# Wide attention: P is multiplied with the tile itself, then with the value-output weights

## What was changed

`v_pe` and its copies go. For each sequence b of a tile, `weigh_pe` multiplies the tile's 64 rows of that sequence with the shares of 64 queries and all heads, in four 64x64 parts of the array, into the two score banks; ScalarE copies one bank and VectorE the other into `PX`. The first weighing stands ahead of the transposes of the tile behind it and the second behind them. `o_pe`, a step later than the old `va_pe`, multiplies `PX` with `WVO`, summing 16 heads in the bank. The sum and the norm of a wide tile come one step later too. Where a head's shares lie in the other 64 partitions than the sequence's rows, `XS` is read, a copy of the tile with its halves exchanged, which SyncE's queue makes by two transfers a tile. (Hunks that only take away unused names and waits are left out.)

```diff
@@ -202,7 +202,8 @@
 
         WRAW = region(0, 3072, "p (m c) -> p c m", c=3)
         QK = region(0, 4096, "p (n c u t) -> p n c u t", n=2, c=2, u=PAIRS)
-        VW = region(4096, 6144, "p (n b u f) -> p n b u f", n=3, b=2, u=PAIRS)
+        XS = region(4096, 1024, "p (t f) -> p t f", t=NT)
+        PX = region(5120, 4096, "p (n a u b q) -> p n a u b q", n=2, a=2, u=PAIRS, b=2)
         WFREE = WALL[:, 0:3, :, :].rearrange("p e w i -> p (e w i)")
         WVT = WFREE[:, 0:1024].rearrange("p (u f) -> p u f", u=PAIRS)
         WVO = WFREE[:, 1024:3072].rearrange("p (a u f) -> p a u f", a=2, u=PAIRS)
@@ -238,6 +239,8 @@
         s_zr = sem("routed_rows_zeroed")
         s_sc = sem("tokens_scattered")
         s_xg = [sem("routed_tokens_loaded_%d" % k) for k in range(4)]
+
+        HALVES = [(s_raw[k], 96) for k in range(4)] + [(s_xg[k], 16 * len(range(k, BLOCKS, 4))) for k in range(4)]
         s_ys = [sem("expert_outputs_stored_%d" % k) for k in range(3)]
         s_yg = [sem("expert_outputs_gathered_%d" % t) for t in range(NT)]
 
@@ -362,7 +363,7 @@
                 pe.wait_ge(*self.norm.ln.at(i + 1))
                 if i + 1 < NT:
                     pe.wait_ge(*self.norm.r.at(i + 2))
-                elif job.after is not None and not self.wide:
+                elif job.after is not None:
                     pe.wait_ge(*job.after.stage.norm.r.at(1))
                 if i >= 1:
                     pe.wait_ge(*self.norm.xev.at(i))
@@ -514,6 +512,9 @@
                 pe.wait_ge(*self.q_ready.at(i + 1))
                 if job.before:
                     pe.wait_ge(*job.before.s_read())
+                if job.ago(3) and job.ago(3).stage.wide:
+                    for s in job.ago(3).stage.px_read(job.ago(3).i, 1):
+                        pe.wait_ge(*s)
                 for b in range(2):
                     pe.wait_ge(*self.kb.at(2 * i + b + 1))
                     q = slice(64 * b, 64 * b + 64)
@@ -710,35 +709,30 @@
                 self.sum, self.rec = Mark("wide_summed", NT), Mark("reciprocals_made", NT)
                 self.share = Mark("shares_made", NT)
                 self.t_mm, self.pt = Mark("p_transposed", 2 * NT), Mark("pT_copied", 2 * NT)
+                self.px_mm = Mark("x_weighed", 2 * NT)
+                self.px_cp = [Mark("weighed_x_copied_act", 2 * NT), Mark("weighed_x_copied_dve", 2 * NT)]
                 self.o_mm = Mark("y_projected", NT)
                 self.wv_mm, self.wv_cp = Mark("wide_v_weights_transposed"), [Mark("wide_v_weights_copied_act"), Mark("wide_v_weights_copied_dve")]
                 self.vo_mm, self.vo_cp = Mark("wide_v_weights_projected"), [Mark("wide_products_copied_act"), Mark("wide_products_copied_dve")]
                 self.norm = Norm(name)
 
             def pt_used(self, i):
-                return self.o_mm.at(i + 1)
+                return self.px_mm.at(2 * i + 2)
 
             def y_read(self, i):
-                return self.norm.r.at(i + 1)
+                return self.sub.at(i + 1)
 
             def kt_used(self, i):
                 return self.s_mm.at(i + 1)
 
             kb_used = kt_used
 
-            def v_read(self, i):
-                return self.fills_read(self.v_fill(i) + 3)
+            def px_read(self, i, b):
+                return [c.at(2 * i + b + 1) for c in self.px_cp]
 
             def by(self, f):
 
-                return DVE_FILLS[self.kind(f)]
-
-            def kind(self, f):
-                if f < 4:
-                    return f
-                if f < 8 * NT - 4:
-                    return (f - 4) % 8
-                return 4 + f % 4
+                return DVE_FILLS[f % 4]
 
             def fills_read(self, f):
 
@@ -808,18 +799,65 @@
                                       XT[:, P * i:P * (i + 1)], start=True, stop=True)
                     m.then_inc(self.f_mm.sem, 1)
 
-            def v_pe(self, pe, job):
-                i = job.i
-                for f in range(4):
-                    b, g = f // 2, f % 2
-                    bank = self.fill(pe, self.v_fill(i) + f)
-                    if f == 0 and job.after and not job.after.stage.wide:
-                        for s in job.after.stage.qk_read(job.after.i):
-                            pe.wait_ge(*s)
+            def weigh_pe(self, pe, job, b):
+
+                i, n = job.i, job.n
+                if b == 0:
+                    pe.wait_ge(*self.pt.at(2 * i + 2))
+                    pe.wait_ge(HALVES[i][0], HALVES[i][1] + 32)
+                    pe.wait_ge(*job.after2_any.s_read())
+                else:
+                    for s in self.px_read(i, 0):
+                        pe.wait_ge(*s)
+                for f in range(2):
+                    cols = slice(64 * f, 64 * f + 64)
                     for a in range(2):
-                        m = pe.matmul(PS[64 * a:64 * a + 64, bank, :], XT[:, SEQ * (2 * i + b):SEQ * (2 * i + b + 1)],
-                                      WVO[:, a, 4 * g:4 * g + 4, :].rearrange("p u f -> p (u f)"), start=True, stop=True)
-                    m.then_inc(self.f_mm.sem, 1)
+                        rows = slice(64 * a, 64 * a + 64)
+                        m = pe.matmul(PS[cols, B_S + a, :], (X if a == b else XS)[rows, i, cols],
+                                      PT[rows, n % 2, :, 64 * b:64 * b + 64], start=True, stop=True)
+                m.then_inc(self.px_mm.sem, 1)
+
+            def va_pe(self, pe, job):
+                self.weigh_pe(pe, job, 0)
+
+            def ty_pe(self, pe, job):
+                self.weigh_pe(pe, job, 1)
+
+            def weighed_copy(self, eng, part, job, b):
+                i, n = job.i, job.n
+                if i >= 2 and b == 0:
+                    eng.wait_ge(*self.o_mm.at(i - 1))
+                eng.wait_ge(*self.px_mm.at(2 * i + b + 1))
+                self.copy(eng, part, PX[:, n % 2, part, :, b, :], PS[:, B_S + part, :].rearrange("p (u q) -> p u q", u=PAIRS))\
+                    .then_inc(self.px_cp[part].sem, 1)
+
+            def v_act(self, act, job):
+                pass
+
+            def first_weighed_act(self, act, job):
+                self.weighed_copy(act, 0, job, 0)
+
+            def ya_act(self, act, job):
+                self.weighed_copy(act, 0, job, 1)
+
+            def ya_dve(self, dve, job):
+                for b in range(2):
+                    self.weighed_copy(dve, 1, job, b)
+
+            def o_pe(self, pe, job):
+                i, n = job.i, job.n
+                for s in self.px_read(i, 1):
+                    pe.wait_ge(*s)
+                if job.before:
+                    pe.wait_ge(*job.before.r_read())
+                if job.ago(2):
+                    pe.wait_ge(*job.ago(2).x_read())
+                for u in range(PAIRS):
+                    for a in range(2):
+                        h = 2 * u + a
+                        m = pe.matmul(PS[:, B_OX, P:2 * P], PX[:, n % 2, a, u].rearrange("p b q -> p (b q)"), WVO[:, a, u, :],
+                                      start=(h == 0), stop=(h == HEADS - 1))
+                m.then_inc(self.o_mm.sem, 1)
 
             def s_pe(self, pe, job):
                 i, n = job.i, job.n
@@ -827,6 +865,9 @@
                     pe.wait_ge(*s)
                 if job.before:
                     pe.wait_ge(*job.before.s_read())
+                if job.ago(3):
+                    for s in self.px_read(i - 3, 1):
+                        pe.wait_ge(*s)
                 for u in range(PAIRS):
                     for a in range(2):
                         rows = slice(64 * a, 64 * a + 64)
@@ -835,23 +876,6 @@
                                           QK[rows, n % 2, 0, u, 64 * b:64 * b + 64], QK[rows, n % 2, 1, u, 64 * b:64 * b + 64],
                                           start=True, stop=True)
                 m.then_inc(self.s_mm.sem, 1)
-
-            def va_pe(self, pe, job):
-
-                i, n = job.i, job.n
-                pe.wait_ge(*self.pt.at(2 * i + 2))
-                for s in self.v_read(i):
-                    pe.wait_ge(*s)
-                if job.before:
-                    pe.wait_ge(*job.before.r_read())
-                if job.ago(2):
-                    pe.wait_ge(*job.ago(2).x_read())
-                for u in range(PAIRS):
-                    for b in range(2):
-                        m = pe.matmul(PS[64 * b:64 * b + 64, B_OX, P:2 * P], PT[:, n % 2, u, 64 * b:64 * b + 64], VW[:, n % 3, b, u, :],
-                                      start=(u == 0), stop=(u == PAIRS - 1))
-                m.then_inc(self.o_mm.sem, 1)
-
 
             def copy(self, eng, part, o, s):
                 return eng.activation(o, s, ACT.Copy) if part == 0 else eng.tensor_copy(o, s)
@@ -1124,9 +1137,7 @@
             return tiles[j] if 0 <= j < len(tiles) else None
 
         def summed(tiles, j):
-
-            t, w = at(tiles, j - 5), at(tiles, j - 4)
-            return w if w and w.stage.wide else t if t and not t.stage.wide else None
+            return at(tiles, j - 5)
 
```

(26 more changed lines are left out.)

## The computation

```python
x = _layernorm(x + L0_attn(x)); x = _layernorm(x + L0_xattn(x, ctx, mask))
x = _layernorm(x + L0_moe(x))                       # top 2 of 8 experts
x = _layernorm(x + L1_attn(x, W_qkv, W_out))        # the wide attention
x = _layernorm(x + L1_xattn(x, ctx, mask)); x = _layernorm(x + L1_ffn(x))

def L1_attn(X, W_qkv, W_out):
    qkv = (X @ W_qkv).reshape(b, s, 16, 64, 3)
    q, k, v = qkv[..., 0], qkv[..., 1], qkv[..., 2]
    weights = softmax(einsum('bqhd,bkhd->bhqk', q, k) / 8.0)
    return einsum('bhqk,bkhd->bqhd', weights, v).reshape(b, s, 1024) @ W_out
```

## Baseline

| | |
|---|---|
| median of 3 runs | 424.06 us (424.05 to 424.59) |
| profiled execution | 424.37 us, span 422.5 us |
| TensorE (PE) busy | 362.3 us, 86% of the span |
| VectorE (DVE) busy | 250.5 us, 59% |
| ScalarE (ACT) busy | 193.4 us, 46% |
| GpSimd (POOL) busy | 164.5 us, 39% |
| chain that ended last | PE 62%, DVE 17%, issue 8% |
| wide stage | about 232 to 351 us of the span |

### One profiled run, no edit

One profiled execution on the slowest core, in us unless ns is written; L12 is line 12 of the kernel. 1 busy time (PEld: TensorE's weight loads), 2 busy tenths in 40 slices (PEclk: granted clock), 3 DMA queues, 4 the chain that ended last, 5 costly groups with the idle time before them and its releaser, 6 DMA issues.

```text
span 422.5 us, 9493 instructions
## 1 busy us (share of the span) xinstructions
PE 362.3 (86%) x3534; PEld 246.9 (58%) x3534; DVE 250.5 (59%) x592; ACT 193.4 (46%) x407; POOL 164.5 (39%) x246
## 2 busy tenths in 40 slices
PE   3889999989870899999995877599999989999893
PEld 2556666666760466656654843456777555667562
DVE  2799988896344134342225367435665567887694
ACT  2466666664560333334332252234444334667441
POOL 2777666634552400000005752402222147563573
PEclk9999999997995699999999799599999999999898
DMA  7899700000640111111101100000000000000000
GB/s 207 235 302 302 243 2 3 2 2 26 206 146 25 31 39 37 37 40 39 37 27 31 39 26 13 2 2 0 3 2 2 2 2 2 2 2 2 2 25 25
DMA packets 35937, 22.93 MB, mean 54 GB/s; under 512 B 4142, under 2 KB 33846, under 8 KB 35766
## 3 DMA queue, kind: packets, MB, share of 16 engines
q1 hardware_dynamic: 34582, 19.63, 16.2%
q0 software_dynamic: 1024, 2.10, 1.6%
q10 hardware_dynamic: 288, 0.62, 0.4%
HBM read 14.60 MB, written 7.73 MB: 53 GB/s over the span
## 4 chain that ended last, share of the span: by engine, by line
PE 62%; DVE 17%; issue 8%; POOL 4%; ACT 4%; DMA 2%; SPq 1%; another core or an unknown queue 1%; POOLq 0%; DVEq 0%; ACTq 0%
PE banks L425 7%; PE banks L1522 6%; PE banks L820 5%; PE banks L522 5%; PE banks L545 5%; PE banks L1483 5%; PE banks L1488 5%; PE banks L851 3%; DVE mx L399 3%; PE banks L807 3%; PE banks L1508 2%; PE banks L494 2%; PE banks L529 2%; PE banks L506 2%; DVE mx L892 2%
## 5 line engine op out<-in xcount | busy, mean ns | idle before, releaser
L669 POOL TENSOR_TENSOR KB<-KT,cst 128x512 f32<-128x512 f32 x48 | 49.3, 1047 | 7.5 <-DVE KT L629 5.6
L434 ACT ACTIVATE PT<-banks 128x512 f32<-128x512 f32 x64 | 35.0, 595 | 33.3 <-PE banks L425 32.1
L1645 POOL DMA_INDIRECT KB<-routed_rows,pos x16 | 15.9, 991 | 86.7 <-DMA routed_rows<-YS 82.6
L329 POOL TENSOR_SCALAR ve<-mv 128x1 f32<-128x1 f32 x40 | 10.6, 265 | 98.1 <-DVE mv L324 97.8
L1501 DVE TENSOR_TENSOR PR<-banks,PR 128x512 f32<-128x512 f32 x23 | 15.9, 692 | 51.8 <-PE banks L1488 42.6
L399 DVE TENSOR_REDUCE mx<-banks 128x16 f32<-128x1024 f32 x32 | 38.7, 1210 | 7.8 <-PE banks L529 5.6
L857 ACT ACTIVATE U<-banks 128x512 f32<-128x512 f32 x40 | 23.9, 597 | 41.7 <-PE banks L820 22.0
L425 PE MATMUL banks<-cst,PR 128*128 128x128 f32 x256 | 36.6, 288 | 6.5 <-POOL PR L886 6.5
L415 ACT ACTIVATE PR<-PR 128x1024 f32<-128x1024 f32 x32 | 33.8, 1057 | 3.1 <-DVE PR L409 2.8
L425 PEld LDWEIGHTS banks<-cst,PR 128*128 128x128 f32 x256 | 29.0, 146 | 10.2 <-POOL PR L886 7.6
L820 PE MATMUL banks<-WALL,XT 128*64 128x512 f32 x128 | 32.3, 611 | 3.0 <-DVE U L857 2.5
(11 more groups left out here) (182 smaller groups left out, 692.5 us busy)
## 6 DMA issues: line engine op xcount, KB each, us to landing
routed_rows<-zero SPq DMA_DIRECT2D x1, 4544.0 KB, 18.4
U<-in_L_ffn_wg_dram SPq DMA_DIRECT2D x8, 256.0 KB, 3.8
U<-in_L_ffn_wu_dram SPq DMA_DIRECT2D x8, 256.0 KB, 4.3
U<-in_L_ffn_wd_dram SPq DMA_DIRECT2D x8, 256.0 KB, 4.8
U<-in_L_attn_W_qkv_dram SPq DMA_DIRECT2D x1, 1536.0 KB, 22.6
XG<-routed_rows SPq DMA_DIRECT2D x23, 64.0 KB, 1.8
routed_rows<-YS SPq DMA_DIRECT2D x23, 64.0 KB, 1.6
cst<-shape_constants ACTq DMA_DIRECT2D x1, 537.0 KB, 4.6
```

What stands on the lines that cost most here:

```text
L434: act.activation(PT[:, n % 2, 4 * m:4 * m + 4, :].rearrange("p r q -> p (r q)"), PS[:, B_PT + m, :], ACT.Copy).then_inc(self.pt.sem, 1)
L669: pool.tensor_tensor(KB[:, n % 2, b], bc(KT[:, n % 2, b, :], 1, 8), bc(cst[:, C_HEAD:C_HEAD + 8], 2, SEQ), ALU.mult).then_inc(self.kb.sem, 1)
```

## Forecast, written ahead of the run

The prediction took TensorE to bound the kernel where the change acts. Costs of +23.5 us and gains of -7.3 us summed to about +16 us, taken as +13 us: 437 us, range 427 to 445.

## Measured

Slower: a run takes 4.7% more time than it did.

The changed kernel takes 445.8 us (443.53 to 446.24, 9 runs) beside 425.31 us for the kernel before (10 runs on the same chip): a ratio of 1.0473, 95% interval 1.0449 to 1.0497. It is slower by about 20 us.

A forecast was written before the change was run, and what follows sets the result against it.

The forecast's parts named there:

- Level work per tile: TensorE per tile: 6.0 us of value projection and old product replaced by matmuls of about 2.2 and 3.9 us.
- Four full steps, +4 us: Full wide steps: new waits, 0.6 us for VectorE's subtraction and about 0.4 us for the residual sum, about +4 us together.
- The gain at the start, -7.3 us: Stage's start: without value tiles the first shares' chain comes about 3.8 us earlier and the next step is 3.5 us shorter.
- The last steps, +3, +7 and +5.5 us: Steps 9, 10 and 11: little or no QK covers VectorE's 6.3 us chain; waits and later 3.9 us products cost this.
- The discount: Whole kernel: the terms' sum of about +16 us lowered to +13 us, since waits may overlap differently.
- The side that did not come: VectorE runs ahead of the waits, moved products fill idle time, the early gain stays: about 420 us; faster given 0.11.

## Review

### Why the prediction was wrong in size, and what made the kernel slower

**The direction and most of the mechanism held.** The forecast was a slower kernel, 437 us with a range to 445, because of waits that the new order brings while the work stays level. The time is 445.8 us beside 425.31 us for the kernel before (ratio 1.0473), just outside. The main cause is the order within a step, not the amount of work: with the same instructions and only the output product moved ahead of the first weighing (and its residual sum ahead of two copies), the kernel takes 427.64 us, beside 423.75 us for the kernel before in the same series (ratio 1.0099). In the changed order the product stands last in the step, VectorE's chain of residual, norm, row sums, maximum and subtraction (6.1 us, 315.8 to 321.9) starts when it ends, and the weighing needs the end of that chain.

**Level work per tile: right.** The value projection and the old product, 6.0 us, went; two weighings of about 1.0 us and a product of 3.84 us came. TensorE's busy time grew by 6.6 us all the same (362.3 to 368.9), but not by work: with the same instructions reordered it is 362.7 us. Some 5.6 us of it is the lower clock in the last steps, told below. The Trainium skill, TensorEngine Tiling (Array Packing), Tiling Modes, says that the array can run as four independent 64x64 tiles; the trace agrees, as four matmuls of one weighing start between 273.58 and 273.60 us and take 0.64 us each.

**Four full steps, +4 us: close.** Four steps in which every part has a tile to work on cost 3.2 us more. In three of them the first weighing waits for the subtraction (1.26, 0.48 and 0.53 us), and two x transposes wait 0.47 and 0.43 us for the residual; the first of the four steps has neither wait.

**The gain at the start, -7.3 us: too small.** Without the value tiles the stretch from the first wide transpose to the fourth tile's scores is 10.5 us shorter. The first shares come 7.6 us sooner after that transpose (27.73 us in place of 35.32), where 3.8 us were forecast; the rest is 2.9 us shorter, where 3.5 were forecast.

**The last steps, +3, +7 and +5.5 us: this is the step that failed.** These are the three steps in which no wide tile is projected any more but tiles are still weighed. They cost 5.6, 8.8 and 7.6 us more than before, 6.5 us above the forecast. The waits for the subtraction came (4.41, 2.93 and 2.28 us), but I priced the matmuls behind them at the full clock. They began at a granted clock of 0.50, 0.54 and 0.50, which is at or near the lower of TensorE's two levels (1.2 GHz, where 1.00 is 2.4 GHz): from the weighing's start to the product's start 5.69, 4.69 and 4.47 us in place of 3.07, which is 5.6 us in all. Without these 5.6 us the three steps cost 3.0, 7.2 and 6.2 us, near the forecast. With useless matmuls in these waits the same stretch took 3.08 us in the first of the three steps, at a granted clock of 1.00, and the kernel 437.26 us (ratio 1.0308). The Trainium skill, TensorE: Matmul & The Clock Gate, Part 1, says of TensorE's clock that "the default state is throttled, and activity releases the throttle"; the trace agrees, with 1.08 us behind 4.41 us of idle time where 0.64 us stood behind filled time.

**The discount: wrong too.** The terms summed to +16 us, and +13 was taken because waits might overlap. No overlap shows: without the clock's 5.6 us the costs of the full and the last steps come to 23.8 us, where 23.5 were forecast. The sum with the clock's 5.6 us would have been 21.8 us, and 20.5 us were measured; that the two are so near is in part luck, since the start gained 3.2 us more than forecast and the profiled execution lost 2.4 us ahead of the wide stage and behind its last steps, which the sum does not hold.

**The side that did not come.** The other side was that VectorE might run ahead of these waits. It does not: it waits 3.06 us for the product itself. Moving the norm in VectorE's order behind the maximum and the subtraction gave 437.23 us (ratio 1.0305), so the chain's length does set the time; writing the first weighing to the transposes' banks, so that it need not wait for the subtraction, gave only 439.75 us (ratio 1.0365), since the transposes then wait 3.10 us for the shares of the same chain.

What stays open is the last 3.9 us of the kernel with the product moved. It is 9.5 us shorter than the kernel before up to the fourth tile's scores, but 4.5, 4.2 and 3.6 us longer in three late steps that each hold a product of 3.84 us: part of what these steps cost is work that comes a step later, in either order. Its scores also wait 5.0 us for copies out of the banks that they share with the second weighing; no run took that away, so that these waits are what is left is not shown.

### What to carry to other kernels

A change that keeps the work level can still cost 5% by where it puts a long matmul group: put it where another engine's chain must be waited for, not behind the wait, and look first at the last steps of a stage, where the work that fills the full steps is missing. Price what stands behind a TensorE wait (of 2.28 to 4.41 us here) at both levels of the clock.

### What the runs showed of the hardware that was not expected

A wait of 2.28 us was already followed by half clock (weighing 1.08 us at a granted clock of 0.50 in the last of the three steps of the changed kernel), while behind a wait of 1.68 us one weighing ran at the full clock (0.61 us) and behind one of 1.64 us another did not (1.08 us), both in the kernel with the norm moved. And matmuls without use, 3.84, 2.50 and 2.05 us of them in the three waits, gave back some 7 us, by the ratios 1.0473 and 1.0308.
